# Attention layer: query and key scratch laid out by rows, three slots for keys and doubled queries, values kept in SBUF

## The edit

The scratch of queries and keys becomes four DRAM tensors of (512, 1024), the high and low parts of each, with a row for each channel. `q_hh` and `k_st` get three slots. The loads of a head are split into `load_qk` (each half of `k_st` and of `q_hh` by itself, four transfers) and `load_lx` (two transfers, two slots as before), and issued at other points. Values are written straight to a tile `v_sb` for all heads; their scratch, its stores, loads and waits go. `dynamic_dma_scratch_size=1024` is set when the program is made.

```diff
--- before.py
+++ after.py
@@ -40,6 +40,7 @@
 EPS = 1e-5
 S_BANK, T_BANK, O_BANK = 0, 4, 6
 ST_BANK = 2
+SLOTS = 3
 QK_ITEMS = 2 * PAIRS * HALVES
 V_ITEMS = N // P
 PJ_ITEMS = KC * HALVES
@@ -51,10 +52,8 @@
 
 
 def layer0(nc, x, w_qkv, w_proj, gn_scale, gn_bias, b_qk, b_v, b_proj, x1_dram):
-
-    q_dram = nc.dram_tensor("q_scratch", (HEADS, 2, HD, N), F32, kind="Internal").ap()
-    k_dram = nc.dram_tensor("k_scratch", (HEADS, 2, HD, N), F32, kind="Internal").ap()
-    v_dram = nc.dram_tensor("v_scratch", (HEADS, N, HD), F32, kind="Internal").ap()
+    q_dram = [nc.dram_tensor(f"q_{p}_scratch", (C, N), F32, kind="Internal").ap() for p in ("hi", "lo")]
+    k_dram = [nc.dram_tensor(f"k_{p}_scratch", (C, N), F32, kind="Internal").ap() for p in ("hi", "lo")]
 
     with ExitStack() as ctx:
         def sb(name, shape, dt=F32):
@@ -72,11 +71,11 @@
 
 
 
-        q_hh = sb("q_hh", [P, 2, N], F32R)
-        k_st = sb("k_st", [P, 2, N], F32R)
+        q_hh = sb("q_hh", [P, SLOTS, N], F32R)
+        k_st = sb("k_st", [P, SLOTS, N], F32R)
         q_lx = sb("q_lx", [P, 2, N], F32R)
         k_hx = sb("k_hx", [P, 2, N], F32R)
-        v_sb = sb("v_sb", [P, 2, KT, HD])
+        v_sb = sb("v_sb", [P, KT, C])
         pt = sb("pt", [P, KT, N])
         acc = sb("acc", [P, 2, N])
         xb = sb("xb", [P, KC, N])
@@ -112,10 +111,8 @@
         qk_lo_done = sem("qk_lo_done")
         v_done = sem("v_done")
         qk_stored = [sem(f"qk_stored_{i}") for i in range(2)]
-        v_stored = [sem(f"v_stored_{i}") for i in range(2)]
-        qk_loaded = [sem(f"qk_loaded_{i}") for i in range(2)]
+        qk_loaded = [sem(f"qk_loaded_{i}") for i in range(SLOTS)]
         lx_loaded = [sem(f"lx_loaded_{i}") for i in range(2)]
-        v_loaded = [sem(f"v_loaded_{i}") for i in range(2)]
         s_ready = sem("s_ready")
         max_done = sem("max_done")
         shift_done = sem("shift_done")
@@ -145,7 +142,6 @@
         w_raw = [raw[:, i * KC * C:(i + 1) * KC * C].rearrange("p (k o) -> p k o", k=KC) for i in range(4)]
         w_parts = [[wq[part][:, :, i * C:(i + 1) * C] for i in range(3)] + [wp[part][:]] for part in range(2)]
         res = raw[:, 0:KC * N].rearrange("p (j n) -> p j n", n=BANK)
-        v_stage = pt[:, 5, :].rearrange("p (a n) -> p a n", a=2)
         qk_stage = [pt[:, 6 + part, :].rearrange("p (a n) -> p a n", a=2) for part in range(2)]
 
         def x_tiles(b):
@@ -185,17 +181,16 @@
                     src = w_proj if block_of == 3 else w_qkv[:, block_of * C:(block_of + 1) * C]
                     sp.dma_start(w_raw[block_of], src.rearrange("(k p) o -> p k o", p=P)).then_inc(w_in[block_of], 16)
 
-                def load_head(head):
-                    e = head % 2
-                    sp.dma_start(k_st[:, e, :].bitcast(F32), k_dram[head].rearrange("p d n -> (p d) n")).then_inc(qk_loaded[e], 16)
-                    sp.dma_start(q_hh[:, e, :].bitcast(F32),
-                                 q_dram[head, 0:1].broadcast_to([2, HD, N])).then_inc(qk_loaded[e], 16)
-                    sp.dma_start(q_lx[0:HD, e, :].bitcast(F32), q_dram[head, 1]).then_inc(lx_loaded[e], 16)
-                    sp.dma_start(k_hx[0:HD, e, :].bitcast(F32), k_dram[head, 0]).then_inc(lx_loaded[e], 16)
-
-                def load_v(head):
-                    sp.dma_start(v_sb[:, head % 2, :, :], v_dram[head].rearrange("(t p) d -> p t d", p=P)
-                                 ).then_inc(v_loaded[head % 2], 16)
+                def load_qk(head):
+                    rows, s = slice(head * HD, (head + 1) * HD), head % SLOTS
+                    for dst, src in ((k_st[0:HD, s, :], k_dram[0]), (k_st[HD:P, s, :], k_dram[1]),
+                                     (q_hh[0:HD, s, :], q_dram[0]), (q_hh[HD:P, s, :], q_dram[0])):
+                        sp.dma_start(dst.bitcast(F32), src[rows, :]).then_inc(qk_loaded[s], 16)
+
+                def load_lx(head):
+                    rows, e = slice(head * HD, (head + 1) * HD), head % 2
+                    for dst, src in ((q_lx[0:HD, e, :], q_dram[1]), (k_hx[0:HD, e, :], k_dram[0])):
+                        sp.dma_start(dst.bitcast(F32), src[rows, :]).then_inc(lx_loaded[e], 16)
 
                 def move_out(b, head):
                     sp.wait_ge(o_done, b * HEADS + head + 1)
@@ -205,45 +200,39 @@
                                      o_stage[c * HD:(c + 1) * HD, :, :].bitcast(F32)).then_inc(o_moved, 16)
 
                 with sp.Fori(0, B) as b:
-                    for i in range(V_ITEMS):
-                        sp.wait_ge(v_done, b * V_ITEMS + i + 1)
-                        sp.dma_start(v_dram[:, i * P:(i + 1) * P, :].rearrange("h p d -> p h d"),
-                                     v_stage[:, i % 2, :].rearrange("p (h d) -> p h d", h=HEADS)).then_inc(v_stored[i % 2], 16)
-                    v_count = sp.to_reg(b * 8 * V_ITEMS + 8 * V_ITEMS)
                     for i in range(QK_ITEMS):
                         tile, half = i // 2, i % 2
                         pair, dst = tile // 2, (q_dram, k_dram)[tile % 2]
                         sp.wait_ge(qk_lo_done, b * QK_ITEMS + i + 1)
                         for part in range(2):
-                            sp.dma_start(dst[2 * pair:2 * pair + 2, part, :, half * BANK:(half + 1) * BANK],
+                            sp.dma_start(dst[part][pair * P:(pair + 1) * P, half * BANK:(half + 1) * BANK],
                                          qk_stage[part][:, i % 2, :]).then_inc(qk_stored[i % 2], 16)
                         if i == 4:
                             for slot in range(2):
                                 sp.wait_ge(qk_stored[slot], b * 16 * QK_ITEMS + 64)
-                            load_head(0)
-                        if i == 5:
-                            for slot in range(2):
-                                sp.wait_ge(v_stored[slot], v_count)
-                            load_v(0)
-                            load_v(1)
-                        if i == 8:
-                            load_head(1)
+                            load_qk(0)
+                        if i == 6:
+                            load_lx(0)
+                        if i == 9:
+                            load_qk(1)
+                        if i == 11:
+                            load_lx(1)
 
                     h_count = sp.to_reg(b * SPLITS + SPLITS)
                     qk_count = sp.to_reg(b * 16 * QK_ITEMS + 16 * QK_ITEMS)
                     for slot in range(2):
                         sp.wait_ge(qk_stored[slot], qk_count)
                     sp.wait_ge(h_lo_done, h_count)
+                    load_qk(2)
                     load_x((b + 1) % B)
                     for h in range(HEADS):
                         if h < HEADS - 2:
                             sp.wait_ge(st_ready, b * HEADS * KT + (h + 1) * KT)
-                            load_head(h + 2)
+                            load_lx(h + 2)
+                        if h < HEADS - 3:
+                            load_qk(h + 3)
                         if h >= 1:
                             move_out(b, h - 1)
-                        if h < HEADS - 2:
-                            sp.wait_ge(pv_ready, b * HEADS + h + 1)
-                            load_v(h + 2)
                     sp.wait_ge(pv_ready, b * HEADS + HEADS)
                     sp.wait_ge(acc_done, b * HEADS * ADDS + HEADS * ADDS)
                     sp.dma_start(res.rearrange("p j n -> p (j n)").rearrange("p (k n) -> p k n", k=KC), x_tiles(b)).then_inc(xr_in, 16)
@@ -289,9 +278,6 @@
                 def exp(b, h, t):
                     if h == 0:
 
-                        if t == 5:
-                            for slot in range(2):
-                                act.wait_ge(v_stored[slot], b * 8 * V_ITEMS + 8 * V_ITEMS)
                         if t == 6:
                             for slot in range(2):
                                 act.wait_ge(qk_stored[slot], b * 16 * QK_ITEMS + 16 * QK_ITEMS)
@@ -513,9 +499,7 @@
                     b_next = b + 1
                     for i in range(V_ITEMS):
                         dve.wait_ge(qkv_ready, b * (QK_ITEMS + V_ITEMS) + i + 1)
-                        if i >= 2:
-                            dve.wait_ge(v_stored[i % 2], b * V_ITEMS * 8 + (i // 2) * 16)
-                        nc.vector.tensor_tensor(v_stage[:, i % 2, :], ps[:, i % 4, :], bv_row[:], ALU.add).then_inc(v_done, 1)
+                        nc.vector.tensor_tensor(v_sb[:, i, :], ps[:, i % 4, :], bv_row[:], ALU.add).then_inc(v_done, 1)
                     for i in range(QK_ITEMS):
                         qk_lo(b, i)
                         for t in early_scores(i):
@@ -570,19 +554,19 @@
 
                 def scores(b, h, t, half):
 
-                    e = h % 2
+                    s = h % SLOTS
                     if t == 0 and half == 0:
-                        pe.wait_ge(qk_loaded[e], b * 4 * 32 + (h // 2 + 1) * 32)
```

(12 more changed lines are left out.)

## The program it belongs to

```python
def _L0_conv_ref(x, gn_scale, gn_bias, qkv_w, qkv_b, proj_w, proj_b):
    B, C, H, W = x.shape              # 8, 512, 32, 32
    num_heads = 8
    head_dim = C // num_heads         # 64
    N = H * W                         # 1024
    h = group_norm(x, gn_scale, gn_bias)
    hf = h.reshape(B, C, N)
    qkv = jnp.einsum('oc,bcn->bon', qkv_w, hf) + qkv_b[None, :, None]
    q, k, v = jnp.split(qkv, 3, axis=1)     # each then (B, num_heads, head_dim, N)
    scale = 1.0 / np.sqrt(head_dim).astype(np.float32)
    attn = jnp.einsum('bhcn,bhcm->bhnm', q * scale, k)
    attn = jax.nn.softmax(attn, axis=-1)
    out = jnp.einsum('bhnm,bhcm->bhcn', attn, v).reshape(B, C, N)
    out = jnp.einsum('oc,bcn->bon', proj_w, out) + proj_b[None, :, None]
    return x + out.reshape(B, C, H, W)
```

## Where the time went without the edit

| | before |
|---|---|
| median of 3 runs | 4492.1 us (4490.34 to 4493.25) |
| profiled execution | 4495.58 us, span 4493.8 us |
| PE busy | 2945.8 us (66%) |
| DVE busy | 1848.0 us (41%) |
| ACT busy | 943.0 us (21%) |
| POOL busy | 1068.3 us (24%) |
| moved by DMA | 354.88 MB, 267678 packets, 149136 of them under 512 B |

### Profiler output for the unedited kernel

The page is one execution under the profiler, slowest core; times in us unless marked ns, Lnnn a source line. Parts: engine busy times, 40 slices in busy tenths (PEclk is TensorE's granted clock), DMA queues, the critical chain, the costliest instruction groups (busy, mean ns, idle before and its releaser), DMA issues. The chain is left out here.

```text
span 4493.8 us, 37086 instructions
## 1 busy us (share of the span) xinstructions
PE 2945.8 (66%) x11776; PEld 2070.8 (46%) x11776; DVE 1848.0 (41%) x2574; ACT 943.0 (21%) x1163; POOL 1068.3 (24%) x453
## 2 busy tenths in 40 slices
PE   4357735692578346844684467546773668999999
PEld 3234523361345224532453334423452345888887
DVE  3146313550355125612561246214631456655554
ACT  1023102220132012201230123002310223323332
POOL 0045103520253015401450055004510342000000
PEclk8678857895789668966797688767886789999999
DMA  3132222322223223222322132313222233222222
GB/s 111 63 89 66 87 70 77 84 80 70 82 71 88 71 72 83 77 72 82 70 78 82 59 94 59 96 62 88 68 85 70 81 79 106 82 82 89 63 91 82
DMA packets 267678, 354.88 MB, mean 79 GB/s; under 512 B 149136, under 2 KB 149776, under 8 KB 267536
## 3 DMA queue, kind: packets, MB, share of 16 engines
q1 hardware_dynamic: 263440, 352.71, 27.3%
q10 hardware_dynamic: 4096, 0.27, 0.1%
HBM read 195.37 MB, written 117.44 MB: 70 GB/s over the span
## 5 line engine op out<-in xcount | busy, mean ns | idle before, releaser
L580 PE MATMUL ps<-k_st,q_hh 128*128 128x512 f32 x1024 | 505.5, 506 | 1387.2 <-DMA q_hh<-q_scratch 909.5
L453 DVE TENSOR_REDUCE half_max<-ps 128x1 f32<-128x512 f32 x1024 | 701.0, 691 | 778.2 <-PE ps L580 771.2
L580 PEld LDWEIGHTS ps<-k_st,q_hh 128*128 128x128 f32 x1024 | 238.8, 234 | 1533.3 <-DMA q_hh<-q_scratch 715.4
L271 POOL TENSOR_TENSOR acc<-acc,pt 128x1024 f32<-128x1024 f32 x384 | 910.4, 2371 | 55.8 <-ACT pt L304 26.3
L271 POOL TENSOR_TENSOR acc<-pt 128x1024 f32<-128x1024 f32 x64 | 153.1, 2393 | 2602.3 <-ACT pt L304 2602.3
L304 ACT ACTIVATE pt<-ps 128x1024 f32<-128x1024 f32 x512 | 521.9, 1025 | 1077.1 <-PE ps L597 1009.9
L478 DVE SCALAR_TENSOR_TENSOR pt<-ps,par,pt 128x512 fp32r<-128x512 f32 x128 | 96.1, 751 | 1276.2 <-ACT pt L286 1276.2
L596 PE MATMUL ps<-q_hh,k_st 128*128 128x512 f32 x1024 | 462.9, 452 | 54.2 <-DMA q_lx<-shift_t 49.9
L617 PE MATMUL ps<-pt,v_sb 128*64 128x512 f32 x2048 | 453.4, 594 | 17.2 <-ACT pt L304 17.2
L597 PE MATMUL ps<-q_lx,k_hx 65*128 65x512 f32 x1024 | 453.0, 442 | 0.0
L286 ACT ACTIVATE pt<-ps,par 128x512 fp32r<-128x512 f32 x128 | 88.0, 688 | 1572.1 <-DMA q_scratch<-pt 855.7
(11 more groups left out here) (104 smaller groups left out, 3235.5 us busy)
## 6 DMA issues: line engine op xcount, KB each, us to landing
q_scratch<-pt SPq DMA_DIRECT2D x128, 256.0 KB
k_scratch<-pt SPq DMA_DIRECT2D x128, 256.0 KB
k_st<-k_scratch SPq DMA_DIRECT2D x64, 512.0 KB
q_hh<-q_scratch SPq DMA_DIRECT2D x64, 512.0 KB
ho<-o_stage SPq DMA_DIRECT2D x128, 256.0 KB, 4.7
xb<-x SPq DMA_DIRECT2D x36, 512.0 KB, 5.5
x_res<-x_scratch SPq DMA_DIRECT2D x66, 256.0 KB, 3.2
v_scratch<-pt SPq DMA_DIRECT2D x64, 256.0 KB, 2.7
```

Source lines behind the costliest of these rows:

```text
L271: nc.gpsimd.tensor_tensor(sums, pt[:, 0, :] if j == 1 else sums, pt[:, j, :], ALU.add).then_inc(acc_done, 1)
L453: nc.vector.tensor_reduce(half_max[:, t, half:half + 1], ps[:, half, :], AX_X, ALU.max, negate=True).then_inc(max_done, 1)
L580: nc.tensor.matmul(ps[:, half, :], q_hh[:, e, t * P:(t + 1) * P], k_st[:, e, half * BANK:(half + 1) * BANK], start=True, stop=True).then_i ...
```

## Timing with the edit

Run time went down by 36.5%.

The kernel after takes 2853.32 us (median of 4 runs, 2849.85 to 2859.52), the kernel before 4492.68 us beside it: a ratio of 0.6353, 95% interval 0.6341 to 0.6364. The profiled execution after took 2852.03 us, its span is 2850.2 us.

What follows compares the result with a forecast made beforehand. The prediction took the first layer's transfers, not an engine, as the bound. Gains of 114 (queries and keys), 45 (attention) and 2 us (values) sum to 161 a batch, about 1,290 in 8: 3,200 us, range 3,060 to 3,370.

Steps and rivals of the forecast that it cites:

- the main mechanism: First layer: transfers with an outer dimension of two use few engines; plain rows speed them, gaining 161 us a batch.
- the length of attention before: Attention stretch in the kernel before: taken as 205 us a batch, TensorE busy for 140.0, with a gain of 45.
- The forecast of the stage after: Attention after the change: seven heads, a shorter last one and small gaps make about 160 us a batch.
- the head of 19.4 us: Attention after the change: a head's 84 recorded matmuls take 19.4 us at the pace of the busy window.
- Queries and keys: Stretch making queries and keys: from 180 us a batch to 66, a gain of 114.
- TensorE's own 48 us: Queries and keys: 208 matmuls, at 87 in 20 us of the busy window, take about 48 us.
- loads crowding the queue: Queries and keys: loads sharing the queue, with waits for VectorE, lengthen the stretch from about 48 to 66 us.
- Values: Values without stores and loads: perhaps 2 us gained, as the stretch from 925 is already 70.6 of 75 busy.
- The third slot: Attention: an extra slot gives a head's loads a whole head of lead, within the forecast gain of 45 us.
- The strongest way to end slower: New transfers still travel on two engines, one more issue per head adds delay: about 4,520 us; slower given 0.03.

## Review

### Why the prediction was wrong

- **The time.** Forecast were 3,200 us, with 3,060 to 3,370 as the range; measured were 2853.32 us, outside it. The direction and the main mechanism held, the gain was sized too small: 161 us a batch forecast, 205 measured.

- **The main cause: transfers on two of the sixteen DMA engines.** The stores of queries and keys and the load of the doubled queries had a slowest dimension of two. In the kernel before, the DMA share was 0.13 while the stores ran, 2.1 engines of 16, at 51 GB/s, with two packets in flight at a time; after the change it was 0.75 in a window of that stretch, at 236 GB/s, mostly with sixteen or more in flight. With those two kinds of transfer split into 64 rows each, and the old layout, two slots and values through DRAM kept, the kernel took 2923.7 us: 1569.6 of the 1639.4 us, or 96%. With one unused row between heads put into the scratch of the kernel after, so that its stores had a slowest dimension of two again, it took 3758.12 us (one run). The forecast had named the outer dimension of two as its reading of why so few engines carried them; the runs show it.

- **The step that failed: the length of attention before.** The prediction took the window from 720 to 925 us for the attention stretch, 205 us, and set its gain at 45 by going to 160. Cut at its own matmuls the stage ran from 694.8 to 933.6 us, 238.6 in the mean. The forecast of the stage after was good (160, measured 156.9), and so was the head of 19.4 us (measured 19.9 in a pair of heads), but the gain was 81.7. The 36.7 us missed, times eight, are 294 of the 347 us of error. The window to 720 had taken 25 us of attention into the stretch before it, and the one from 925 another 9. The window for queries and keys, 540 to 720 us, was off at both ends; that its 180 us came near the measured 178.0 was luck, since the 23 us missed at its start (the stage began at 516.9) about made up for the 25 taken from attention.

- **Queries and keys: 66 us forecast, 54.4 measured.** TensorE's own 48 us were right (49.12 busy in 53). The rest was put on VectorE and on loads crowding the queue. Little of that crowding came: the DMA share was 0.65 over the stretch, and ScalarE waited 64.4 us for stores in all 8 batches, where it had been 1,332. The gain was 123.6 us where 114 was forecast.

- **Values: 2 us forecast, none measured in their own stage** (23.4 to 23.6). Their way through DRAM may show elsewhere: with the transfers split but values still through DRAM, the stretch of queries and keys took 65.5 us, with values on chip and two slots 54.5. ScalarE waited 264 us for stores in the first of these, against 64 after the whole change. But the two kernels also differ in the layout by rows, the number of stores (four an item against two), the points at which loads are issued and `dynamic_dma_scratch_size`, so the cause of this share, some 86 us in all, stays open.

- **The third slot, which the forecast counted on to give the loads a head of lead, gives nothing.** With two slots and the rest of the change the kernel took 2837.97 us, 15 less. The lead seems to matter for slow transfers: with the doubled queries loaded by one broadcast transfer again and three slots, attention took 166.7 us; with that load and two slots it took 221.2, in a kernel that had only its stores split. These two differ in more than the slots, so the size of that isn't shown.

- **The strongest way to end slower** was that the new transfers still travel on two engines. They don't: a new store lands in 2.1 to 2.4 us, where 256 KB at the old 51 GB/s would take 5.

### What to carry to other kernels

When a stretch is bound by transfers, read its DMA share times 16 before its GB/s. Here a steady 2 of 16 went with transfers whose slowest dimension was two; their shape, not their bytes, set the time, and splitting them into 64 rows each took 1569.6 us off without any new layout or buffer. With a slot that gave the slow transfer more lead, part of it was hidden, but it still stood in front of others (3090.18 us against 2853.32). Before sums are made, cut the windows at the first instruction of each stage; here windows 25 us off the edges cost more of the forecast than any wrong mechanism.

### What the runs showed of the hardware that was not expected

- With the doubled queries loaded by one broadcast transfer of two copies, issued a head ahead, the kernel after took 237 us more (3090.18 against 2853.32), and transfers behind the broadcast came late: loads of the next input landed in 20.3 us instead of 7.5, and stores of 128 rows were waited for up to 14.3 us, where it was 4.9. In the kernel before with only its stores split, the load of the high keys behind the broadcast landed in 17.1 us, and in 5.8 once the broadcast was split too.

- The third slot did not pay. In the kernel after, with three slots, TensorE stood 22.0 us before the transposed scores (L580) with no cause in the profile ("issue"); with two slots and the rest of the change it was 3.1 at the same matmul (there L578). Waits of TensorE, three slots first:

```profile
PE ps L580 <- issue: 22.0, 19, 3.5
PE ps L580 <- DMA q_lx<-shift_t: 16.6, 15, 2.6
```

```profile
PE ps L578 <- DMA q_lx<-shift_t: 20.4, 22, 2.6
...
PE ps L578 <- issue: 3.1, 9, 0.8
```

  Both rows together are 38.6 us with three slots and 23.5 with two, and the 15.1 between them is as much as the 15 us by which the kernel with two slots was faster. What made TensorE stand there with three slots stays open; the wait for the transfers that spread the shifts, by itself, was no longer (16.6 against 20.4).

- TensorE's own time fell by 249 us because of its clock. In the stretch of queries and keys the granted clock was 0.65 before, a mix of the two levels of 1.2 and 2.4 GHz, with TensorE busy for 66.59 of 177 us, and 1.00 after, with 49.12 of 53; the mean plain score matmul went from 506 to 411 ns (rows below, before first). The Trainium skill, "TensorE: Matmul & The Clock Gate", section "What's actually happening", says that the throttled state is the default and that activity releases it; the rows agree.

```profile
L580 PE MATMUL ps<-k_st,q_hh 128*128 128x512 f32 x1024 | 505.5, 506 | 1387.2 <-DMA q_hh<-q_scratch 909.5
...
L564 PE MATMUL ps<-k_st,q_hh 128*128 128x512 f32 x1024 | 414.5, 411 | 23.9 <-DMA q_hh<-q_hi_scratch 11.7
```
